# Moving two jobs from matmuls to gathers, and two late masks to GpSimd

**Trace summary.** The page is one execution under the profiler, slowest core; times in us unless marked ns, Lnnn a source line. Parts: engine busy times, 40 slices in busy tenths (PEclk is TensorE's granted clock), DMA queues, the critical chain, the costliest instruction groups (busy, mean ns, idle before and its releaser), DMA issues.

```text
span 79.0 us, 1833 instructions
## 1 busy us (share of the span) xinstructions
PE 69.8 (88%) x530; PEld 58.7 (74%) x532; DVE 57.4 (73%) x187; ACT 36.8 (47%) x109; POOL 46.6 (59%) x82
## 2 busy tenths in 40 slices
PE   4999998686999479999999999999999989999900
PEld 1295375355874338998999999999999969999800
DVE  1149986787899799634844776998889999995330
ACT  2986914314335853872555566966603051313100
POOL 7896734960268880887886868506740568685000
PEclk9999999999999999999999999999999999999995
DMA  0889999999700000012100700001211013755952
GB/s 20 258 283 305 388 387 426 433 415 413 297 17 8 0 0 6 21 46 74 36 9 5 202 0 13 0 0 33 66 33 42 8 33 109 256 183 186 312 176 81
DMA packets 5473, 11.02 MB, mean 140 GB/s; under 512 B 1272, under 2 KB 3772, under 8 KB 5080
## 3 DMA queue, kind: packets, MB, share of 16 engines
q1 hardware_dynamic: 3578, 8.37, 28.3%
q10 hardware_dynamic: 1134, 1.66, 5.9%
q0 software_dynamic: 752, 0.88, 4.3%
HBM read 8.06 MB, written 2.84 MB: 138 GB/s over the span
## 4 chain that ended last, share of the span: by engine, by line
PE 45%; DVE 36%; issue 8%; DVEq 4%; ACT 2%
PE ps L904 11%; PE ps L702 6%; PE ps L867 5%; PE ps L839 5%; PE ps L738 5%; DVE pick_late L1239 4%; DVE acc L1210 4%; PE ps L711 4%; PE ps L876 3%; DVE y L1198 3%; DVE pick_early L1239 3%; DVE sort_pick L1129 2%; DVE stats L980 2%; DVE expert_weights L1152 2%; DVEq L1124 2%
## 5 line engine op out<-in xcount | busy, mean ns | idle before, releaser
L644 ACT ACTIVATE act_hid<-ps,expert_weights 128x128 f32<-128x128 f32 x52 | 14.9, 369 | 8.2 <-PE ps L867 7.5
L867 PE MATMUL ps<-xT,expert_weights 128*128 (+1 forms) x104 | 14.0, 278 | 0.3
L876 PE MATMUL ps<-expert_weights,act_hid 128*128 (+1 forms) x104 | 13.6, 276 | 0.0
L867 PEld LDWEIGHTS ps<-xT,expert_weights 128*128 128x128 f32 x104 | 12.6, 192 | 0.6 <-issue 0.6
L876 PEld LDWEIGHTS ps<-expert_weights,act_hid 128*128 128x128 f32 x104 | 12.6, 192 | 0.0
L545 POOL DMA_INDIRECT attention<-table_rows,tok_place x8 | 8.1, 1017 | 5.8 <-DMA table_rows<-acc 3.7
L904 PE MATMUL ps<-table,pick_late 128*128 128x256 f32 x80 | 11.4, 291 | 0.1
L702 PE MATMUL ps<-zeros 128*128 128x512 bf16 x26 | 9.8, 485 | 1.2 <-DVE zeros L963 1.2
L904 PEld LDWEIGHTS ps<-table,pick_late 128*128 128x128 f32 x80 | 10.1, 189 | 0.3 <-DVE pick_late L1239 0.3
L522 POOL DMA_INDIRECT rows_by_expert<-wide_rows,source_int x6 | 7.4, 1239 | 3.6 <-issue 3.6
L529 POOL DMA_INDIRECT tok_place<-row_places,tok x8 | 7.9, 992 | 2.4 <-issue 2.4
(11 more groups left out here) (163 smaller groups left out, 134.1 us busy)
## 6 DMA issues: line engine op xcount, KB each, us to landing
expert_weights<-w SPq DMA_DIRECT2D x1, 2064.0 KB, 12.4
expert_weights<-w SPq DMA_DIRECT2D x1, 2048.0 KB, 16.8
mm_in<-x_mm SPq DMA_DIRECT2D x1, 1536.0 KB, 7.4
out<-attention ACTq DMA_DIRECT2D x5, 256.0 KB, 2.9
b_sb<-b SPq DMA_DIRECT2D x1, 512.0 KB, 17.6
acc<-rows_by_expert SPq DMA_DIRECT2D x1, 390.0 KB
table_rows<-acc SPq DMA_DIRECT2D x5, 64.0 KB, 1.5
w<-weights SPq DMA_DIRECT2D x1, 260.0 KB, 2.7
```

The source lines that it names most:

```text
L644: act.activation(act_hid[:, b % 2, c, :], ps_hid[b % 2][:, c, :], ACT.Gelu, bias=w1_step[b][:, F + c:F + c + 1]).then_inc(gelu_done, 1)
L867: mm = pe.matmul(ps_hid[b % 2][:, c, :], w1_step[b][:, c * P:(c + 1) * P], xT[:, one(b, b - experts[b]), :], start=True, stop=True)
L876: mm = pe.matmul(ps_y[b % 2], act_hid[:, b % 2, c, :], w2_sb[:, one(b, experts[b]), c, :], start=(c == 0), stop=(c == FC - 1))
```

**Timings so far.**

| | before |
|---|---|
| median of 3 runs | 81.04 us (80.6 to 81.56) |
| the profiled execution's own time | 80.81 us |
| span of the profiled execution | 79.0 us |
| TensorE busy | 69.8 us (88%) |
| VectorE busy | 57.4 us (73%) |
| GpSimd busy | 46.6 us (59%) |
| ScalarE busy | 36.8 us (47%) |
| granted TensorE clock, mean | 0.989 |

**Task.**

```python
h = _L0_tok_ref(x, ...)                      # x: (32, 128) tokens, h: (32, 128, 128)
h = h + _L0_attn_ref(_layernorm(h), ...)     # softmax(q - k) * v, row by row
h = h + _L0_ffn_ref(_layernorm(h), ...)      # argmax expert, gelu(xt @ w1 + b1) @ w2 + b2
return h
```

**Modification.** 22 jobs are made by matmuls and 10 by gathers. Of the second part's masks three (tiles 0 to 2) are made during the expert steps, and three (tiles 3 to 5) behind the splits of the last table tiles. The last part has six jobs (768 tokens); its masks for tiles 0 and 1 are made by GpSimd, behind the last table tile and ahead of the gathers. VectorE adds groups 4 and 5 between the last part's masks. The lists of stores and copies follow the new number of groups.

```diff
-MM_JOBS = 24
+MM_JOBS = 22
...
-STORES = ((0, 2), (2, 4), (4, 6), (6, 8), (8, 10), (10, 11), (11, GROUPS))
-COPIES_AHEAD = (4, 4, 8, 8, 10, 11, 11)
+STORES = ((0, 2), (2, 4), (4, 6), (6, 8), (8, 9), (9, 10), (10, GROUPS))
+COPIES_AHEAD = (4, 4, 8, 8, 9, 10, 10)
...
-    SECOND = {9: (0, 1, 2), 10: (3, 4, 5)}
+    POOL_PICKS = 2
+    SECOND = {9: (0, 1), 10: (2,)}
...
-        DMA_PARTS = ((0, 4), (4, 6), (6, DMA_JOBS))
+        DMA_PARTS = ((0, 4), (4, 8), (8, DMA_JOBS))
...
+            pool.wait_ge(tab_done, TILES)
+            for t in range(POOL_PICKS):
+                a, b = PICK_PARTS[3]
+                pool.tensor_scalar(picks(t, a, b), mm_tok[:, a:b], row_id[:, t, :], None, ALU.is_equal
+                                   ).then_inc(pool_pick_done, 1)
...
-                pe.wait_ge(pick_done, part * TILES + t + 1)
+                if part < 3:
+                    pe.wait_ge(pick_done, part * TILES + t + 1)
+                elif t < POOL_PICKS:
+                    pe.wait_ge(pool_pick_done, t + 1)
+                else:
+                    pe.wait_ge(pick_done, part * TILES + t + 1 - POOL_PICKS)
...
             rest_and_low_of_last()
+            for t in range(3, TILES):
+                picking(t, 1)
             for t in range(TILES):
                 picking(t, 2)
             for c in range(FIRST_GROUPS):
                 join(c)
-            for t in range(TILES):
+            for t in range(POOL_PICKS, TILES):
                 picking(t, 3)
-            for c in range(FIRST_GROUPS, GROUPS):
+                if t == 3:
+                    join(4)
+                    join(5)
+            for c in range(6, GROUPS):
                 join(c)
```

More of the change, by code:

```diff
@@ L322, in build @@
         pick_done = sem("pick_done")
+        pool_pick_done = sem("pool_pick_done")
         picked = sem("picked")
```

**After the run.** New time over old: 1.0575, so slower.

The changed kernel takes 86.13 us (median of 4 runs, 85.05 to 86.44), against 81.15 us of the kernel before (median of 4 runs) on the same chip: a ratio of 1.0575, with a 95% interval of 1.045 to 1.07. The ratio goes by the fast runs alone, without the one of 86.44 us, and is not the ratio of the two medians. The prediction was 81.4 us, with a range up to 82.8.

A forecast was written before the change was run, and what follows sets the result against it. The prediction took GpSimd's gather chain to end last, by a little, ahead of TensorE's: -1.0 us start, +2.7 gathers, -1.4 landing, sum +0.3 us. Forecast 81.4 us, range 80.0 to 82.8.

The forecast's parts named there:

- the start of the gathers: On GpSimd: gathers could start 1.3 us earlier, at 60.9, but with two masks in front start at about 61.2 us.
- 0.9 to 1.6 us for each of the two masks on GpSimd: Masks ahead of the gathers on GpSimd: 0.9 to 1.6 us each, estimated from a 128-column cast in 0.41 us.
- the pace of 1.33 us a gather: GpSimd's gather chain: each of the two added gathers was priced at 1.33 us.
- The last table tile 1.3 us earlier: On VectorE: three masks moved behind the splits bring the last table tile, at 59.62 us before, forward some 1.3 us.
- TensorE's chain 1.4 us shorter: On TensorE: with 22 jobs one group of matmuls falls away, so its chain ends 1.4 us earlier.
- A shorter landing at the end: After the last gather's issue: its landing falls from 4.8 us towards the median 2.6, taken as 3.4 us.
- Two more gathers for 2.7 us: End of GpSimd's gather chain: two added gathers cost +2.7 us, with the last issue ending at 74.2 us.
- The strongest way to slower: At the kernel's end: landing stays at 4.8 us and GpSimd masks take 1.6 us each, giving 82.9 us; slower 0.38.

**Why the prediction was wrong.**

The step that failed is the start of the gathers. The prediction took 0.9 to 1.6 us for each of the two masks on GpSimd, from a cast of 128 columns in 0.41 us, and so a first gather at about 61.2 us. The masks took 2.49 and 5.31 us, and the first gather started at 67.19 us instead of the 62.19 of the kernel before. These 5.0 us are as much as the median rose, from 81.15 to 86.13 us: the time for two more gathers (+2.8 us) and the shorter end behind the last one (-2.6 us) nearly cancel.

Two things are in the 7.8 us. By itself such a mask takes 2.2 us: with VectorE held until both were made, the second took 2.19. The upper end of the estimate, 1.6 us, thus lay 0.6 us short; a cast of 128 columns says little on the price of a column. VectorE makes the same mask in about 0.55 us (four in 2.19 us, with all masks given to it). The rest, some 3.1 us in the second mask, is waiting. VectorE's five masks of 1,024 columns ran at full speed beside it (3.39 us, against 3.43 before), which fits GpSimd standing still for most of that time; its second mask ended at 67.0 us, in the last of VectorE's chain of masks.

The main cause is this: the two masks stand on GpSimd ahead of the gathers and took 7.8 us there, the end of the kernel hangs on GpSimd, and beside VectorE's masks GpSimd's work can be held up for several microseconds. The wait is not bound to the two masks. With these given back to VectorE and all else of the change kept, the gathers did start at 60.84 us, as the prediction had it without GpSimd's masks (60.9); but the first took 5.04 us and the second 3.44, and the kernel took 85.30 us. When VectorE was held, so that its masks stood from 63.51 to 68.75 us, a gather that began at 63.64 ended at 68.88: the wait moved with VectorE's masks. So the prediction had a second fault: it carried the pace of 1.33 us a gather over from the kernel before, where the gathers beside masks took 1.01 to 1.05 us each:

```profile
60.97 3.43 DVE L1239 TENSOR_SCALAR pick_late<-mm_in,acc 128x1024 fp32r<-128x1024 f32 x5
```

```profile
63.55 1.02 POOL L545 DMA_INDIRECT attention<-table_rows,tok_place  x1 [0.31 <-issue]
```

In the changed kernel this fault did not show, as most of its gathers came behind the masks (1.35 us each on average). With all masks on VectorE, short breaks between them left the first gather at 5.30 us, but those beside the last masks at 1.0 to 1.1, and the kernel took 83.41 us. The two GpSimd masks alone, put into the kernel before, cost 4.4% (85.07 us).

What stays open is by what means VectorE's masks hold GpSimd up, and why the gathers of the kernel before got through. The SBUF addresses of the masks are not the reason (with those of the kernel before, for all but five small tiles, 84.66 us and a first gather of 5.05 us), nor is it enough to move the masks by 0.29 us in the kernel before (81.26 us). All gathers of the table's rows that took over 2 us began within some 0.13 us behind a mask's start. With the three masks moved behind the splits and all masks on VectorE, a mask started at 60.82 us and the first gather at 60.84. That is a pattern, not a proof; and earlier in the kernel before, a gather that began 0.04 us ahead of a VectorE conversion of 1.75 us took 2.19 us.

The Trainium skill's page "SBUF — State Buffer", section "Who interferes with whom", has a rule for this: VectorE in a two-port mode (a `tensor_scalar`, as the masks are, can be in one) and GpSimd share a pair of ports, whoever starts first holds it for the whole instruction, and the other blocks, descriptor generation for a gather included. The trace agrees in part for that gather of 2.19 us: it came through 0.40 us behind the end of the one conversion, though it had begun 0.04 us ahead of it. It does not agree for the chains of masks, where a whole instruction is not the unit: VectorE's masks waited about 0.5 us for a GpSimd mask that takes 2.2, five of them ran at full speed while such a mask was under way, and the gather of 5.04 us waited through the ends of five masks and ended 1.0 us after the sixth.

The other steps of the prediction:

- The last table tile 1.3 us earlier: it was 0.93 earlier in the changed kernel (58.69 against 59.62 us) and 1.35 earlier (58.27) with all masks on VectorE, where the granted clock was full up to there.
- TensorE's chain 1.4 us shorter: with all masks on VectorE its last addition started 1.5 us earlier (73.54 against 75.07 us). In the changed kernel it started at 76.22, 1.15 later, in the main as VectorE's masks waited for GpSimd's.
- A shorter landing at the end: from the start of the last gather to the third store's issue it was 2.9 us instead of 4.8 (79.3 to 82.2); the prediction's 3.4 us erred on the long side.
- Two more gathers for 2.7 us: they took 2.8 us more in the changed kernel.
- The strongest way to slower had the masks at 1.6 us and the landing at 4.8, for 82.9 us. Its own terms give more: a last table tile done at 58.7 us and two masks of 1.6 us put the first gather at 61.9 us at the earliest, 0.7 us behind 61.2, which with 1.4 us for the landing makes 83.5 us, outside the stated range. The time passed 82.9 us by 3.2 us, by another mechanism.
- The lower granted clock early in the changed kernel's profile, of which the prediction had nothing, is a small part: with all masks on VectorE the clock was full there, the last table tile came 0.4 us earlier (58.27 against 58.69), and the kernel still took 85.30 us. The one run of the changed kernel with a higher mean clock (0.966 against 0.93) took 85.05 us, 1.1 us below the median.

**What to carry to other kernels.**

Work put on GpSimd beside a chain of VectorE's masks is not to be priced by a short neighbour of another size: price it in the stretch where it will stand, as its length there may be set by VectorE's chain and not by itself (2.2 us alone, 5.3 beside it). That gathers passed beside VectorE in one order of the work does not say that they will in another; when instructions are moved, look first at what GpSimd issues in that stretch, above all when the last chain hangs on it. And before giving work to an engine that ends last, check that the work is not faster where it is: VectorE made such a mask in a quarter of the time.

**What the runs showed of the hardware.**

- A mask of 768 columns on GpSimd took 2.19 us with VectorE idle, 2.9 ns a column. The Trainium skill's page "GPSIMD Engine Reference", section "3.1 Elementwise — side-by-side cycle accounting", has about 2.6 cycles an element for an operation of two inputs; at the 1.2 GHz of that page this is an estimate of 1.7 us for 768 columns. The mask has one input and a scalar for each row, and the measurement decides: 2.19.
- A gather that waits for VectorE can wait through several mask boundaries, not only for the end of one mask. With breaks of 0.14 us between VectorE's masks the first gather still took 5.30 us, through six breaks.
- The granted clock can fall in the middle of a kernel that looks dense. With GpSimd's masks in the kernel before, TensorE was busy for 0.65 and 0.98 us of two stretches of 2 us, then ran at the lower level (1.2 GHz) for some 3 us; a group's ten matmuls took 2.09 and 2.23 us instead of 1.44, about 1.4 us in all. The table by stretches (us, busy time of PE, which is TensorE's matmuls, PEld, its weight loads, DVE, which is VectorE, ACT, which is ScalarE, and POOL, which is GpSimd, then granted clock, DMA share, GB/s):

```profile
64.00:66.00 2.00, 0.65 (x5) 0.33 (x3) 2.00 (x3) 0.74 (x3) 2.00 (x1) 1.00 0.00 0
66.00:68.00 2.00, 0.98 (x4) 0.56 (x4) 2.00 (x3) 0.00 (x0) 1.84 (x2) 1.00 0.04 8
68.00:70.00 2.00, 1.78 (x11) 1.58 (x12) 2.00 (x7) 0.00 (x0) 1.69 (x2) 0.83 0.11 29
70.00:72.00 2.00, 2.00 (x12) 1.91 (x11) 2.00 (x4) 0.77 (x2) 1.39 (x3) 0.50 0.71 243
```
